# Metaformer block on eight cores: constants directly behind x, qkv whole on the second queue, small weights later, and five more filler matmuls at the start

**Trace summary.** How to read it: one execution, slowest core, us unless ns; L and a number is a source line. 1 busy time by engine, 2 the same in 40 slices (tenths; PEclk the granted TensorE clock), 3 DMA queues, 4 the chain that set the end, 5 groups by cost and what they waited for, 6 DMA issues and landing times.

```text
span 51.7 us, 833 instructions; the slowest of 8 cores (42.3 to 51.7 us)
## 1 busy us (share of the span) xinstructions
PE 46.7 (90%) x280; PEld 34.4 (67%) x281; DVE 25.5 (49%) x98; ACT 19.6 (38%) x49; POOL 17.0 (33%) x35
## 2 busy tenths in 40 slices
PE   3999089999999999999999998999999999999900
PEld 2331087999586768776845525789648999999900
DVE  3842706154820969101910137188855228898530
ACT  0093303443067330745070641079034935445000
POOL 5705047999999992000000000000440570000000
PEclk9999999999999999999999999999999999999997
DMA  0295999999100000000000000000000000000011
GB/s 0 63 98 135 201 277 282 261 252 247 33 0 0 0 0 0 0 0 0 13 0 0 0 0 0 0 6 0 0 0 0 13 0 0 0 0 0 0 37 39
DMA packets 1731, 2.53 MB, mean 49 GB/s; under 512 B 496, under 2 KB 1488, under 8 KB 1728
## 3 DMA queue, kind: packets, MB, share of 16 engines
q1 hardware_dynamic: 1456, 2.28, 18.7%
q10 hardware_dynamic: 272, 0.21, 2.5%
HBM read 2.39 MB, written 0.10 MB: 48 GB/s over the span
## 4 chain that ended last, share of the span: by engine, by line
PE 79%; DMA 9%; SPq 2%; ACT 2%; DVE 1%; issue 1%
PE ps L840 10%; DMA cst<-in_consts 9%; PE ps L706 7%; PE ps L696 6%; PE ps L648 6%; PE ps L721 5%; PE ps L712 5%; PE ps L797 5%; PE ps L655 4%; PE ps L622 4%; PE ps L828 4%; PE ps L831 3%; PE ps L829 3%; PE ps L657 2%; PE ps L684 2%; PE ps L633 1%
## 5 line engine op out<-in xcount | busy, mean ns | idle before, releaser
L622 PE MATMUL ps<-const-bfloat16-1.0 128*128 128x512 bf16 x19 | 7.2, 521 | 0.8 <-PEq L954 0.8
L469 DVE TENSOR_REDUCE row_max<-ps 128x4 fp32r<-128x1024 f32 x4 | 4.8, 1222 | 6.3 <-PE ps L696 6.3
L341 ACT ACTIVATE probs<-ps 128x512 f32<-128x512 f32 (+1 forms) x10 | 4.5, 513 | 6.9 <-PE ps L712 6.9
L299 POOL TENSOR_TENSOR rstd<-var_eps,half_power 128x1 f32<-128x1 f32 x2 | 1.2, 604 | 17.2 <-DVE squares L531 17.1
L840 PE MATMUL ps<-w_sb,hid 128*128 128x96 f32 x48 | 6.6, 269 | 0.0
L840 PEld LDWEIGHTS ps<-w_sb,hid 128*128 128x128 f32 x48 | 6.1, 191 | 0.0
L390 ACT ACTIVATE hid<-ps 128x256 f32<-128x256 f32 x12 | 4.5, 383 | 3.7 <-PE ps L831 3.7
L622 PEld LDWEIGHTS ps<-const-bfloat16-1.0 128*128 128x128 bf16 x20 | 2.6, 134 | 3.4 <-issue 3.0
L706 PE MATMUL ps<-neg_ident,row_max 128*128 128x256 f32 x16 | 4.4, 417 | 0.0
L828 PE MATMUL ps<-t_hi,w_hi 97*128 97x256 f32 x12 | 4.2, 352 | 0.0
L296 POOL TENSOR_TENSOR w_lo<-w_sb,w_hi 97x384 fp32r<-97x384 f32 x4 | 4.0, 998 | 0.3
(11 more groups left out here) (154 smaller groups left out, 87.0 us busy)
## 6 DMA issues: line engine op xcount, KB each, us to landing
w_sb<-in_w SPq DMA_DIRECT2D x1, 672.0 KB, 7.9
w_sb<-in_w SPq DMA_DIRECT2D x1, 576.0 KB, 8.6
upc_sb<-in_upc SPq DMA_DIRECT2D x1, 248.0 KB, 5.7
b_sb<-in_b SPq DMA_DIRECT2D x1, 192.0 KB, 8.6
choose_b<-in_choose SPq DMA_DIRECT2D x1, 112.0 KB, 5.2
small_sb<-in_small ACTq DMA_DIRECT2D x1, 103.7 KB, 4.7
out<-acc SPq DMA_DIRECT2D x2, 48.0 KB, 1.6
cst<-in_consts SPq DMA_DIRECT2D x1, 92.0 KB, 4.6
```

Of the source, the lines that this page charges most:

```text
L341: nc.scalar.activation(probs[:, h, some, :], scores[:, some, :], ACT.Exp, scale=SCALE).then_inc(exp_done, 1)
L469: nc.vector.tensor_reduce(row_max[:, h:h + heads, :].rearrange("p h c -> p (h c)"), some, AX.X, ALU.max).then_inc(a_max, heads)
L622: nc.tensor.matmul(bank(k)[:, 0:blocks * P], ones(P), ones(blocks * P), start=True, stop=True)
```

**Old kernel.**

| of the profiled execution | |
|---|---|
| spans of cores 0 to 7 | 51.7, 43.1, 50.8, 49.9, 51.2, 42.3, 51.0, 49.8 us |
| core 0: busy PE, DVE, ACT, POOL | 46.7, 25.5, 19.6, 17.0 us |
| core 0: fillers before the first wait | 10, from 0.78 us on, 0.43 us each |
| core 0: xn complete | 5.59 us |
| core 0: `cst` issued, to landing | 1.96 us, 4.6 us |
| core 0: first and second part of qkv issued, to landing | 1.34 us, 2.2 us; 1.35 us, 3.6 us |
| core 0: small weights issued, to landing | 2.21 us, 4.7 us |
| scores (L696), one matmul, median | 497 ns on core 0, 331 ns on core 5 |

**Reference program.**

```python
x = x + conv_ref(ln(x), qkv_w, dwx_w, dwx_b, dw_w, dw_b, pw_w, pw_b)
t = tokens(x)
t = t + ffn_ref(ln(t), gate_w, gate_b, w1, b1, w2, b2)

# conv_ref, on y = ln(x), R = 4, 8 heads, top 4 of 16 windows
xc = y.reshape(B, Hc, r, Wc, r, C).mean(axis=(2, 4))         # 4x4 poolings
q, k, v = split(xc @ qkv_w.T)
attn = einsum('bhqd,bhkd->bhqk', q, k) * scale
_, indices = top_k(attn, 4)
xo = softmax(attn) @ v
Q, K, V = split(y @ qkv_w.T)                                  # all tokens
yo = attention of each window's Q over K, V of its 4 chosen windows
z = 0.5 * dwconv3x3(upsample(xo), dwx_w) + 0.5 * yo
z = dwconv3x3(z, dw_w) @ pw_w.T + pw_b
```

**Change tried.** The table `cst` is issued second on SyncE's queue, directly behind its half of x. The qkv weights go whole on ScalarE's queue, behind the other half of x. The small weights move to SyncE's queue behind `choose`, and ScalarE's sum over `pw` moves behind the two roundings of the projections. TensorE runs 14 fillers instead of 10 ahead of its first wait, and 2 instead of 1 behind the poolings.

```diff
-WARM_START, WARM_HEAD, WARM_MAP, WARM_NORM, WARM_NORM_LAST, WARM_ROUND = 10, 1, 1, 5, 2, 1
+WARM_START, WARM_HEAD, WARM_MAP, WARM_NORM, WARM_NORM_LAST, WARM_ROUND = 14, 2, 1, 5, 2, 1
...
             sp.dma_start(xs[0:HALF, :, :], x_tok[0:HALF]).then_inc(x_in, 16)
-            sp.dma_start(wts[0:C // 2, :], qkv[0:C // 2, :]).then_inc(qkv_in, 16)
             sp.dma_start(cst[:, :], consts).then_inc(cst_in, 16)
             sp.dma_start(ind_b[:, :], ind).then_inc(ind_in, 16)
             sp.dma_start(choose_b[:, :], choose).then_inc(choose_in, 16)
+            sp.dma_start(small_all[:, :], small).then_inc(small_in, 16)
             sp.dma_start(upc_sb[:, :], upc).then_inc(upc_in, 16)
...
             act.dma_start(xs[HALF:P, :, :], x_tok[HALF:P]).then_inc(x_in, 16)
-            act.dma_start(wts[C // 2:C, :], qkv[C // 2:C, :]).then_inc(qkv_in, 16)
-            act.dma_start(small_all[:, :], small).then_inc(small_in, 16)
+            act.dma_start(wts[:, :], qkv).then_inc(qkv_in, 16)
...
-            act.wait_ge(qkv_in, 32)
+            act.wait_ge(qkv_in, 16)
...
-            act.wait_ge(small_in, 16)
-            nc.scalar.activation(pw_part[:, :], pw_sb, ACT.Copy, scale=1.0 / C, accum_out=pw_mid[:, C:C + 1]).then_inc(pw_mean_done, 1)
...
             rounded(0)
             rounded(1)
+            act.wait_ge(small_in, 16)
+            nc.scalar.activation(pw_part[:, :], pw_sb, ACT.Copy, scale=1.0 / C, accum_out=pw_mid[:, C:C + 1]).then_inc(pw_mean_done, 1)
...
             pe.wait_ge(pooled_done, 1)
-            pe.wait_ge(qkv_in, 32)
+            pe.wait_ge(qkv_in, 16)
```

**Effect.** The changed kernel took 45.25 us (median; 45.17 to 46.09), the kernel before beside it 53.47 us (52.92 to 53.63). The forecast was 45.3 us.

What follows compares the result with a forecast made beforehand. The prediction took the slowest core, held back by TensorE's low clock, as the bound: a fast core's 43.1 us plus 0.3 late start plus 1.9 between span and time gives 45.3 us, range 44.3 to 52.6.

Steps and rivals of the forecast that it cites:

- That the cores differ in clock and not in work: Whole kernel: the slowest core sets the time; TensorE's clock differs, cores 1 and 5 ending at 43.1 and 42.3 us, core 0 at 51.7.
- The sum: Whole kernel: core 1's 43.1 us, plus 0.3 for the late start and 1.9 between span and time, gives 45.3 us.
- late start: Transposes on the slowest core: they start up to 0.3 us later than before, but the middle runs at the high clock.
- the prediction's own end of the fillers: Ahead of the poolings: four added fillers last 1.7 us at the low level, reaching 6.9 us; about 5.6 on a risen core.
- the case in which some core falls again: Behind the poolings: if the pooled copy comes 1 us late on top, some core falls again; time about 53 us.
- That fourteen fillers lift a late core: Ahead of the poolings: with four fillers added and less idling, a late core gets unbroken work until its clock rises.
- the limit on idling: Between fillers and poolings: the idle stretch, 1.41 us on core 0, falls below the 0.83 us that core 1 withstood.
- The constants: Loads on core 0: the constants leave about 0.6 us earlier and should land near 6.0 us instead of 6.6.
- The price of qkv on one queue: Loads: qkv, whole on one queue, may land near 6 us instead of 5; VectorE makes the low weights before the pooled copy.
- the second filler: Behind the poolings: a second filler covers TensorE's wait for the pooled copy for 0.2 us.

**Why the prediction was right, and which steps of it were not.**

**The main cause of the outcome is TensorE's clock in the middle of the kernel, and what sets it are the fillers.** With only the four start fillers and the one behind the poolings added, and the loads left alone, the kernel took 45.61 us beside 53.94. With only the loads moved it took 53.98. With the loads moved and no start filler at all it took 55.34, seven cores at the low level through all the scores and the eighth through most. The whole change took 45.25 us.

**That the cores differ in clock and not in work** was the reading on which the prediction stood, and it was right. Before, a score matmul had a median of 497 ns on core 0 and 331 ns on core 5 with the same program; after, it is 330 ns on the cores shown. Comparing a low core of before with one of after whose poolings begin at the same time (6.62 and 6.67 us), the stretch up to the convolution shrank from 27.2 to 19.1 us and the rest stayed at 17.9.

**The sum** took the span of a core that was already fast, 43.1 us, added 0.3 us for a late start on the slowest core and 1.9 us between span and time: 45.3 us, against 45.25 measured. That it comes so near is in part luck. The 0.3 us was counted from 6.62 us, where the latest core of the kernel before began its poolings, but it was added to the span of a core that had begun them at 6.03. By the prediction's own end of the fillers, 6.9 us, the late start would be 0.9 us and the sum 45.9. What the runs showed is 0.5 us: on the core that rose last the fourteen fillers take 6.05 us from 0.78 on, the poolings start at 6.67, and its span is 43.6 us. And between the longest span and the time lay 1.8 us, not 1.9. The range was not of a piece either: it ended at 52.6 us, while the case in which some core falls again was put at about 53.

Why the slowest core decides so much: in the seven executions of the kernel before beside the experiments, 38 of the 56 cores were low (spans of 47.9 us or more) and no execution had eight high ones. In 13 executions of three kernels with fourteen start fillers none of the 104 cores was over 44.3 us. A gain of a core from 51 to 43 us is worth nothing until the last one makes it.

**That fourteen fillers lift a late core** was right, but nothing in the profile before showed how many it takes. Ten fillers end at 5.2 us at the low level, and on core 0, still low when its poolings began, the high level came only some 20 us later, however busy TensorE was. With ten fillers and the loads moved, one core idled 0.80 us behind them and ran its score matmuls at 496 ns. Fourteen fillers took from 4.69 to 6.05 us on the cores of one execution of the changed kernel, where fourteen low ones would take 6.14, so the cores rose anywhere from about the eighth to the fourteenth. With the old loads they took 6.11 us on one core, which rose only as they ended. So fourteen had nothing to spare, and that they sufficed on all 104 cores is luck as far as the prediction goes. Nor was it shown that the work has to be unbroken: three cores of the kernel before ran all ten fillers at the low level (4.43 us), idled 0.83, 0.90 and 1.03 us, and began their poolings at the high one (0.34 us for a pair of matmuls, against 0.50 on a core that was low). The Trainium skill, "TensorE: Matmul & The Clock Gate", section "What's actually happening", says that the array's clock is halved unless the engine has been busy, and that the same kernel can rise after a different number of matmuls from run to run. On the second point this case's traces agree: 4.69 against 6.05 us for the same fourteen. On the first they agree only in part: a core of the kernel before was busy throughout from 8 to 24 us and stayed at the low level.

**The step that failed is the limit on idling.** The prediction said that the idle stretch ahead of the poolings falls below the 0.83 us that one core had withstood, and took this as what keeps the clock. The stretch ahead of the poolings did shrink (to 0.26 us on one core of the changed kernel, to nothing on the other seven), but 0.83 us is no limit. With ten fillers and the loads moved a core fell after idling 0.65 us and then 0.60 us a little later. With fourteen fillers and the old loads a core idled 1.16 us and kept the high level. The two main kernels say the same: a core of the kernel before fell after 0.90 us of idling, and one of the changed kernel kept its clock over 0.87. What sets these cases apart was not settled; the core that kept its clock over 1.16 us had run some seven of its fillers at the high level (14 fillers in 4.70 us), and the one that fell after 0.90 had run none there (10 in 4.43 us, the pace of 1.2 GHz throughout). But the core that kept its clock over 0.83 us had run none there either, and cores that had run some of their fillers high fell after 1.34 and 1.47 us, so it would be a matter of amounts at best. That is an argument from a few traces and was not tested.

**The constants** were forecast to land 0.6 us earlier, near 6.0 us on core 0. They landed at 4.4, that is 2.2 us earlier: from issue to landing they took 3.1 us instead of 4.6. (On all cores of the two profiled executions it was 3.2 to 4.6 us before and 2.5 to 3.2 after; with one filler less behind the poolings it was again up to 4.1.) This term was mis-sized, and it did not matter: on that core xn was complete only at 5.8 us and the fillers ended at 6.4, and on seven of eight cores TensorE did not wait behind its fillers at all.

**The price of qkv on one queue** was seen rightly in kind. On core 0 it landed at 6.6 us instead of 5.0, later than the forecast's 6, the pooled copy came late, and TensorE idled 0.87 us. That delay is what made this execution the longest: the coarse projections began 1.1 us later than on a core whose poolings began at about the same time, and the span is 44.3 us against 43.1. The forecast feared instead that a core might fall there. None did in five executions, and with one filler less behind the poolings (45.32 us) none did either. So the second filler, credited with covering 0.2 us of that wait, has no effect that shows. Together the loads and the second filler are worth little: the kernel with only fillers added took 45.61 us, and the one with the loads moved too and one filler fewer behind the poolings took 45.32.

**What to carry to other kernels.**

When the same program has spans of 42 and 51 us on different cores, compare the duration of one matmul form on both before looking for a wait; here 497 against 331 ns pointed to the clock at once. Size fillers for the core that rises last, and judge them by how many of all cores are high, since the time is that of the slowest. Moving a load to shorten the wait behind the fillers did not replace them: alone it gave nothing.

**What the runs showed of the hardware that was not expected.**

- Of the low cores, only those that rose and fell show it in the granted clock: 0.50 on core 2 of before from 8 us on. Cores that never rose ahead of the scores show 1.00; without start fillers all eight means are 0.994 to 1.000, though a score matmul takes 496 ns on seven of them.
- A core at the low level did not come back although TensorE was busy throughout: 2.00 of each 2.00 us from 8 to 24 us on core 0 of before. It came back while the weighting ran, at 26 to 28 us, with its matmuls on 32 columns of the array each; what brings it back was not tested. That work alone does not do it: on core 7 of the kernel without start fillers both stretches of the weighting ran low, 1.93 and 2.05 us.
- The length of an idle stretch alone did not decide whether the clock fell: 1.16 us was withstood and 0.65 plus 0.60 was not. And a core can rise in such a stretch: three cores of before had ten low fillers in front of it and high poolings behind it.
